# Expert gates stored by expert and fetched in one transfer a step; both reads of x moved into the slots of a round

### Which function is being tuned?

```python
xn = _layernorm(x, axis=-1)
x = x + attn(xn) + ffn(xn)

def ffn(xt):
    up_s = jnp.einsum('th,seh->tse', xt, shared_up)
    shared = jnp.einsum('tse,she->th', gelu(up_s), shared_down)
    probs = jax.nn.softmax(xt @ router_w.T, axis=-1)
    topk_p, topk_i = jax.lax.top_k(probs, TOP_K)
    gate = jnp.zeros_like(probs).at[arange[:, None], topk_i].add(topk_p)
    up_r = jnp.einsum('th,reh->tre', xt, routed_up)
    act = gelu(up_r) * gate[:, :, None]
    routed = jnp.einsum('tre,rhe->th', act, routed_down)
    return shared + routed

def step(S, inp):                     # attention: one step of the gated delta rule
    q_t, k_t, v_t, g_t, b_t = inp
    S = S * jnp.exp(g_t)[..., None, None]
    kv = jnp.einsum('bhk,bhkv->bhv', k_t, S)
    delta = (v_t - kv) * b_t[..., None]
    S = S + k_t[..., :, None] * delta[..., None, :]
    return S, jnp.einsum('bhk,bhkv->bhv', q_t, S)
```

### Which lines change?

The gates are laid out by expert, then by tile of tokens, in SBUF (gfull) and in the DRAM scratch, so the two experts of a step lie there as two rows of 512 floats. A step's gates are then one transfer of 256 KB instead of two of 128 KB, in contiguous rows of 2 KB instead of 512 bytes. In SyncE's program the read of xin and the store of the output move from the round's start to step 1, and the read of xres to step 7. The counts of the semaphores follow.

```diff
--- before.py
+++ after.py
@@ -203,7 +203,7 @@
         keep = sb("keep", [P, TILES, E])
         keep2 = sb("keep2", [P, TILES, E])
         gun = sb("gun", [P, TILES, E])
-        gfull = sb("gfull", [P, TILES, E])
+        gfull = sb("gfull", [P, E, TILES])
         gateT = sb("gateT", [P, P])
         gates = sb("gates", [P, DEPTH, HALF])
         hid = sb("hid", [P, DEPTH, HALF])
@@ -262,7 +262,7 @@
         h2T, gelT = of[:, 0:N], of[:, N:2 * N]
         ogf = og[:, :, :].rearrange("p a n -> p (a n)")
         xx2 = tiles(ogf[:, 0:N])
-        gate_scr = [nc.dram_tensor(f"scratch_gate{k}_dram", (TILES, E, P), F32, kind="Internal").ap()
+        gate_scr = [nc.dram_tensor(f"scratch_gate{k}_dram", (E, TILES, P), F32, kind="Internal").ap()
                     for k in range(2)]
 
         ps = ctx.enter_context(nc.psum_tensor("ps", [P, 8, 512], F32))
@@ -297,7 +297,7 @@
         er_ready = Signal("router_exp_ready", 1)
         gate_ready = Signal("gate_ready", 1)
         gate_stored = Signal("gate_stored", 16)
-        gate_loaded = [Signal(f"gates{n}_loaded", 32 * len(ROUTED) // DEPTH) for n in range(DEPTH)]
+        gate_loaded = [Signal(f"gates{n}_loaded", 16 * len(ROUTED) // DEPTH) for n in range(DEPTH)]
         hid_ready = Signal("hidden_gated", len(ROUTED))
         zexp_ready = Signal("zexp_ready", 2)
         gb_ready = Signal("decay_beta_ready", 1)
@@ -453,7 +453,7 @@
             def store_gate(g):
 
                 sp.wait_ge(*copied(g, "gateT"))
-                sp.dma_start(gate_scr[g % 2].rearrange("t e n -> (t e) n"), gateT[:]).then_inc(gate_stored.sem, 16)
+                sp.dma_start(gate_scr[g % 2].rearrange("e t n -> (e t) n"), gateT[:]).then_inc(gate_stored.sem, 16)
 
             def load_gate(q, at_):
 
@@ -463,12 +463,9 @@
                 before = q * len(ROUTED) + at_ - DEPTH
                 if before >= 0:
                     sp.wait_ge(hid_ready.sem, before + 1)
-                for e in range(2):
-                    row = gate_scr[q % 2][4 * hf:4 * hf + 4, 2 * (m - 1) + e, :]
-                    sp.dma_start(gates[e * (P // 2):(e + 1) * (P // 2), at_ % DEPTH, :]
-                                 .rearrange("p (t n) -> p t n", n=P),
-                                 row.unsqueeze(0).broadcast_to([P // 2, 4, P])) \
-                        .then_inc(gate_loaded[at_ % DEPTH].sem, 16)
+                two = gate_scr[q % 2][2 * (m - 1):2 * m, 4 * hf:4 * hf + 4, :].rearrange("e t n -> e (t n)")
+                sp.dma_start(gates[:, at_ % DEPTH, :], two.unsqueeze(1).broadcast_to([2, P // 2, HALF])) \
+                    .then_inc(gate_loaded[at_ % DEPTH].sem, 16)
 
             def load_behind(r, i):
 
@@ -481,13 +478,13 @@
             def round_(r):
 
                 p, g = r - 1, r
-                if g < groups:
-                    load_again(g)
-                if g + 1 < groups:
-                    load_next(g)
-                if p >= 1:
-                    store(p - 1)
                 for i in range(NSTEPS):
+                    if i == 1 and g + 1 < groups:
+                        load_next(g)
+                    if i == 1 and p >= 1:
+                        store(p - 1)
+                    if i == 7 and g < groups:
+                        load_again(g)
                     if i == 4 and g < groups:
                         store_gate(g)
                         if g == 0:
@@ -897,7 +894,7 @@
                                               op0=ALU.is_le, op1=ALU.mult))
                 link(dve.tensor_tensor(keep2[:], keep[:], gt[:], ALU.add))
                 link(dve.tensor_tensor(gun[:], keep2[:], er[:], ALU.mult))
-                dve.tensor_tensor(gfull[:], gun[:], bc_last(erec[:, :], E), ALU.mult).then_inc(gate_ready.sem, 1)
+                dve.tensor_tensor(gfull[:, :, :].rearrange("p e t -> p t e"), gun[:], bc_last(erec[:, :], E), ALU.mult).then_inc(gate_ready.sem, 1)
 
             def decay_and_beta(g, link):
 
@@ -1067,7 +1064,7 @@
                     p, n = step(r, i)
                     at_ = gated(n) - 1
                     arrived = gate_loaded[at_ % DEPTH]
-                    dve.wait_ge(arrived.sem, arrived.at(p, 32 * (at_ // DEPTH + 1)))
+                    dve.wait_ge(arrived.sem, arrived.at(p, 16 * (at_ // DEPTH + 1)))
                     dve.wait_ge(*copied(p, "up", n))
                     h = hid[:, hid_at(p, n), :]
                     dve.tensor_tensor(h, h, gates[:, at_ % DEPTH, :], ALU.mult).then_inc(hid_ready.sem, 1)
@@ -1363,7 +1360,7 @@
 
                 pe.wait_ge(gate_ready.sem, gate_ready.at(g, 1))
                 pe.wait_ge(*room(g, "gateT"))
-                pe.transpose(bank(g, "gateT")[:, 0:P], gfull[:, :, :].rearrange("p t e -> p (t e)"), ident) \
+                pe.transpose(bank(g, "gateT")[:, 0:P], gfull[:, :, :].rearrange("p e t -> p (e t)"), ident) \
                     .then_inc(filled(g, "gateT"), 1)
 
             def up(r, i):
```

### What did one profiled run look like?

One profiled execution on the slowest core, in us unless ns is written; L12 is line 12 of the kernel. 1 busy time (PEld: TensorE's weight loads), 2 busy tenths in 40 slices (PEclk: granted clock), 3 DMA queues, 4 the chain that ended last, 5 costly groups with the idle time before them and its releaser, 6 DMA issues.

```text
span 1202.4 us, 42848 instructions
## 1 busy us (share of the span) xinstructions
PE 921.9 (77%) x19112; PEld 658.7 (55%) x19408; DVE 792.3 (66%) x1883; ACT 593.4 (49%) x967; POOL 319.7 (27%) x356
## 2 busy tenths in 40 slices
PE   2765597868979598785987779786887959887874
PEld 1444464656646465564746556475655647465663
DVE  2676277873887547884678847786488846787453
ACT  3564357345664257542674445753565526743220
POOL 1030026220253104430152302621045211422132
PEclk9778699978998699896998879997898969997896
DMA  4025011341114311142212401133111422132100
GB/s 124 6 60 133 19 37 39 84 96 38 25 42 90 81 46 41 40 98 51 55 40 64 107 26 40 41 88 90 42 42 38 92 45 55 39 81 65 52 8 17
DMA packets 166087, 68.36 MB, mean 57 GB/s; under 512 B 71952, under 2 KB 163344, under 8 KB 165904
## 3 DMA queue, kind: packets, MB, share of 16 engines
q1 hardware_dynamic: 165904, 65.62, 22.7%
HBM read 52.49 MB, written 13.11 MB: 55 GB/s over the span
## 4 chain that ended last, share of the span: by engine, by line
PE 40%; DVE 30%; issue 14%; ACT 13%; DMA 1%; POOL 1%; SPq 0%; POOLq 0%; DVEq 0%; ACTq 0%
PE ps L1263 16%; PE ps L1244 13%; DVE conv L872 9%; PE ps L1388 5%; PE ps L1451 3%; PE ps L1250 2%; DVE hid L1073 2%; DVE conv L1029 1%; ACT xin L640 1%; ACT sq L690 1%; PE ps L1296 1%; ACT conv L686 1%; ACT hid L756 1%; DVE xn L933 1%; DVE og L1107 1%
## 5 line engine op out<-in xcount | busy, mean ns | idle before, releaser
L513 POOL TENSOR_TENSOR omr<-oms,small 128x4 f32<-128x4 f32 x64 | 33.9, 529 | 547.6 <-DVE oms L1097 547.6
L1388 PEld LDWEIGHTS ps<-wdown,hid 128*128 128x128 f32 x1152 | 147.4, 194 | 41.7 <-issue 35.2
L872 DVE SCALAR_TENSOR_TENSOR conv<-raw,vecs,conv 128x1024 f32<-128x1024 f32 x96 | 152.9, 1592 | 23.9 <-ACT conv L624 21.6
L1244 PE MATMUL ps<-xnT,wup 128*128 128x512 f32 x288 | 162.7, 649 | 2.5 <-DVE og L1140 2.2
L1388 PE MATMUL ps<-wdown,hid 128*128 128x128 f32 x1152 | 158.9, 283 | 0.5 <-DVE hid L1073 0.5
L767 ACT ACTIVATE delta<-ps 128x256 f32<-128x256 f32 x64 | 24.6, 384 | 209.3 <-PE ps L1263 209.3
L1256 PEld LDWEIGHTS <-ident_b 128*128 128x128 bf16 x296 | 30.2, 102 | 171.8 <-issue 65.0
L543 POOL TENSOR_TENSOR og<-og,ogate 128x128 f32<-128x128 f32 x128 | 66.3, 539 | 170.4 <-DVE og L1107 170.4
L1073 DVE TENSOR_TENSOR hid<-hid,gates 128x512 f32<-128x512 f32 x128 | 92.5, 723 | 19.3 <-ACT hid L756 15.5
L756 ACT ACTIVATE hid<-ps 128x512 f32<-128x512 f32 x144 | 85.5, 594 | 37.0 <-PE ps L1244 36.0
L1244 PE MATMUL ps<-hn,wproj 128*128 128x512 f32 x192 | 94.0, 613 | 3.3 <-ACT rl L728 2.3
(11 more groups left out here) (155 smaller groups left out, 1966.9 us busy)
## 6 DMA issues: line engine op xcount, KB each, us to landing
gates<-scratch_gate_dram SPq DMA_DIRECT2D x256, 128.0 KB, 4.8
xin<-in_x_dram SPq DMA_DIRECT2D x8, 512.0 KB, 7.5
xres<-in_x_dram SPq DMA_DIRECT2D x8, 512.0 KB, 6.7
scratch_a_dram<-xin SPq DMA_DIRECT2D x8, 512.0 KB, 2.6
rl<-scratch_a_dram SPq DMA_DIRECT2D x32, 128.0 KB, 3.5
scratch_t_dram<-raw SPq DMA_DIRECT2D x8, 512.0 KB, 2.6
rl<-scratch_t_dram SPq DMA_DIRECT2D x32, 128.0 KB, 3.6
out_dram<-og SPq DMA_DIRECT2D x8, 512.0 KB, 3.3
```

The lines of the kernel that those rows point to most:

```text
L513: link(pool.tensor_tensor(tmp, src, k_(eps).broadcast_to(list(src.shape)), ALU.add))
L872: ins = dve.scalar_tensor_tensor(out=cv, in0=raw[:, b4, :, i:i + T], scalar=w, in1=cv, op0=ALU.mult, op1=ALU.add)
L1244: pe.matmul(bank(g, *job), lhs, rhs, start=True, stop=True).then_inc(filled(g, *job), 1)
L1388: ins = pe.matmul(ps[:, BANK_Y, t * P:(t + 1) * P], h[:, t * P:(t + 1) * P], wdown[:, m, :], start=(m == 0 and t == 0), stop=(m == BLKS - ...
```

### How long did it take before?

| what | value |
|---|---|
| time, median of 3 runs | 1210.42 us (1203.04 to 1211.34) |
| the profiled execution: its own time, its span | 1204.18 us, 1202.4 us |
| mean granted clock of TensorE | 0.877 |
| busy: PE, PEld, DVE, ACT, POOL | 77%, 55%, 66%, 49%, 27% |
| chain that ended last: PE, DVE, issue, ACT, DMA | 40%, 30%, 14%, 13%, 1% |
| main DMA queue: packets, MB, share of 16 engines | 165904, 65.62, 22.7% |
| instruction queues (q8, q14): packets, MB | 183, 2.73 |
| gate loads: count, KB each, median to landing | 256, 128.0, 4.8 us |
| xin, xres loads: count each, KB each, median to landing | 8, 512.0, 7.5 and 6.7 us |
| DVE idle until a gate load landed | 1.7 us, once |
| DVE idle until mergeZ was done (L946, put down to PE) | 64.9 us, 8 times |

### Did it help?

The edit cost 5.9% of the run time.

The changed kernel takes 1279.81 us (median of 4 runs, 1278.14 to 1283.96), the kernel before 1210.88 us in the same comparison: a ratio of 1.0588, 95% interval 1.0536 to 1.064. It is 69 us slower, where 1188 us had been forecast. The profiled execution has a span of 1282.2 us; TensorE is busy for 925.9 us (921.9 before), VectorE for 792.7 (792.3). No engine's busy time rose by more than 4 us, so the time went into waits.

The account below looks back on a forecast made before the run. The prediction took TensorE, in two bursts of 256 tiny matmuls at a round's end, to bound the kernel. 1210 - 17 - 8, with some 3 us given back, made about 1188 us, range 1172 to 1208.

Parts of the forecast that it names:

- TensorE's stops in the merges: End of a round: VectorE can't finish ttb or start the next chain before the merges; its idle time there is 64.9 us.
- TensorE's second stop: First merge at a round's end: instruction fetch queued behind reads of x; moving them saves an estimated 17 us over the kernel.
- 3 are given back elsewhere: Slots 1 and 7 of the round: some 3 us of the saving given back.
- The single terms as written: Second stop, saving per round: 2.8 us in a usual round, 0.7 where only xres is read, about 5 in round 0.
- The first stop: Round's end, under loads of rl and gates: 4.5 us against 1.98; one gate transfer with 2 KB pieces may save 8 us.
- The gates' own latency: VectorE's waits for the gates: 1.7 us in all, so shortening this latency gives nothing.
- The strongest way to the slower side: Slots: moved reads stop TensorE's fetches 2.8 us twice in 8 rounds, 45 us against 25 saved, about 1230; slower by over 1%: 0.05.
- the 8 us term: Stop at a round's end that begins before the reads of x: larger gate pieces may halve its excess, some 8 us.

### Why was the prediction wrong?

**The main cause.** The kernel took 1279.8 us instead of 1210.9 because the new gate transfer holds up the store of the inverse to DRAM. This transfer lists the two experts first, in front of the 64 partitions that read each, and ran on two of the core's 16 DMA engines: 13.2% busy share and about 50 GB/s while gates moved alone, 5.2 us for 256 KB. In a round read closely in the trace, six of them are issued in 20 us ahead of the store; the last landed at 725.50 us, though the store was issued at 713.08. The store's semaphore is raised 16 times: 14 times by 719.02 us, the last two at 726.74 and 726.75, behind the gates. Over the rounds it lands after 12.4 us (median) instead of 2.6. VectorE waits for the inverse, and TensorE and the next round wait for VectorE. With the dimensions in the other order (64 first), the same single transfer of 256 KB in the same 2 KB pieces, the kernel took 1188.2 us instead of 1279.8. VectorE's wait for the inverse was 35.6 us instead of 115.8: 80.2 of the 91.7 us. Its waits for gates, 7.6 us in the changed kernel and none in this one, add to that. With the gates' part of the change alone the kernel took 1279.6 us (one run), and with the reads of x moved alone it was faster than before, so nothing else in the change has a part in the loss. That gain of the moved reads, 13.8 us, doesn't show where the gate transfer runs on two engines (1279.8 us with the reads moved, 1279.6 without); no run says why.

The Trainium skill, "DMA: Bandwidth & Descriptors", section "Why a DMA increments its semaphore by 16 and not by 1", states the rule: a transfer is split over the largest number of engines up to 16 that divides the slowest dimension, larger than 1, of both access patterns; for a source of 2 x 64 x 512 and a destination of 128 partitions that works out to 2. The same section says that the engines used each raise the semaphore by 1 and the issuing sequencer adds the rest at once. The traces agree with both: 32 transfers to one gate buffer raised its semaphore in 96 events, three each (two engines and the sequencer), in the changed kernel, and in 512 events, sixteen each, with 64 as the first dimension.

**Step by step.**

- *TensorE's stops in the merges hold up VectorE and the next round, so time saved there counts:* right. With only the reads of x moved, VectorE's wait for the merges fell from 64.9 to 54.6 us and the kernel's time from 1206.9 to 1193.0.
- *The reads of x lengthen TensorE's second stop at a round's end, the one inside the first merge, by holding up instruction fetch; moving them saves 17 us, of which 3 are given back elsewhere:* right in mechanism, and in the net by two misses that cancel. With the reads moved alone the eight stops shrank by 22.0 us (33.5 to 11.5), each ending 1.2 to 1.5 us after a packet of the instruction queue that no longer came late; but the kernel gained 13.8 us, so some 8 were given back. The trace shows a loss at the merge itself: TensorE's wait for ScalarE's copy between the two merges rose from 2.3 to 17.1 us. The single terms as written, 2.8 us in five usual rounds, 0.7 and 5, add up to 19.7 and not 17.
- *The first stop, ahead of the first merge, is of the same kind, and a gate transfer in larger pieces saves 8 us of it:* this step failed. In the same round the first stop is 4.59 us before, 4.56 with the reads of x moved and 4.84 with transfers of 2 KB pieces over all engines, and 15.64 us in the changed kernel, where VectorE waits 15.00 us and not 3.95 for the inverse to come back from DRAM. TensorE stood there because the first merge needs the inverse that VectorE turns after that load: its first matmul starts 1.42 to 1.44 us after that turn began in every round of both kernels. The label "issue" hid a wait for data. Ahead of the merge of the last round, whose first stop was 1.98 us, TensorE had other work until 0.6 us before the turn began. What 2 KB pieces bring is small: with two transfers a step the whole change took 1189.8 us against 1193.0 with the reads of x moved alone, and the intervals of their ratios to the kernel before overlap (0.9824 to 0.9896, 0.9849 to 0.9923).
- *The gates' own latency costs nothing, so the gate transfer can only help:* this step failed, and it was the costly one. The transfer was judged by its bytes and the size of its pieces, not by how many engines it spreads over, and its waiting reader was looked at, not what is issued behind it. VectorE's idle time for the gates themselves rose only from 1.7 to 7.6 us, while its wait for the inverse rose from 33.7 to 115.8.
- *The strongest way to the slower side is that the moved reads stop TensorE's instruction fetch in the slots, 1230 us:* it didn't happen. With the reads of x moved alone the kernel was faster.

The forecast of 1188 us is what the change takes when its transfer spreads over all engines (1188.2 us with 64 as the first dimension, 1189.8 with two transfers a step). That agreement is in part luck: the 8 us term had no cause behind it, and the saving and the give-back of the moved reads were both too small.

### What carries over to other kernels?

When transfers are merged or an access pattern gets a new leading dimension, read the slowest dimension of both sides before counting bytes and pieces: keep 64 or 128 outermost, or two transfers of 64 partitions, rather than one that starts with a 2. Judge a transfer off the critical path also by what is issued behind it: here it had slack for its own reader, and the unrelated store behind it paid ten microseconds a round. A stop labelled "issue" ahead of a burst can be a wait for data: look at what the burst reads and when that was ready. A stop labelled "issue" inside a burst can be instruction fetch: look for a packet of an instruction queue that ends shortly before the engine goes on.

### What did the runs show of the hardware?

- A gate transfer on two engines moved about 50 GB/s in pieces of 2 KB and 47 GB/s in pieces of 1 KB, with a busy share of about 13% of the 16 at the former. The store of the inverse, whose semaphore is raised 16 times, moved 403 to 429 GB/s at its fullest in the kernel before.
- A transfer that is spread over all engines has landed when its slowest share has: 14 of the store's 16 landed 7.7 us before the two that stood behind the gates.
- TensorE's instruction fetch is held up by data in flight: at a merge the instruction queue's 16 KB packet started 3.1 to 6.5 us after the burst's start with reads of x in flight and 0.8 to 2.0 us after it with those reads moved away.
- The price was not in proportion to the bytes. Halving the bytes of each narrow transfer (half of the gating left out) brought the kernel to 1188.7 us, the same as with wide transfers of full size: with 2.8 us each the last one landed 2.7 us before the store was issued. Sizes in between were not run.
- The clock explains little of the loss. The mean granted clock was 0.852 in the changed kernel, 0.877 before and 0.876 with wide transfers, but TensorE's busy time rose only from 921.9 us before to 925.9. The granted clock fell where TensorE waited: in the round shown it was 1.00 from 690 to 713 us and 0.77 in the 14 us after, with TensorE busy for 5.1 of them.
